# The first tile's x by long runs into free buffers, and the last P4 behind P3 in two banks

**Profile.** The page is one execution under the profiler, slowest core; times in us unless marked ns, Lnnn a source line. Parts: engine busy times, 40 slices in busy tenths (PEclk is TensorE's granted clock), DMA queues, the critical chain, the costliest instruction groups (busy, mean ns, idle before and its releaser), DMA issues.

```text
span 1249.8 us, 15689 instructions; the slowest of 8 cores (1246.1 to 1249.8 us)
## 1 busy us (share of the span) xinstructions
PE 1232.3 (99%) x5738; PEld 997.3 (80%) x5738; DVE 695.6 (56%) x717; ACT 288.2 (23%) x436; POOL 493.3 (39%) x354
## 2 busy tenths in 40 slices
PE   7999999999999999999999999999999999999997
PEld 6887767888888777788888867688888876778886
DVE  5539566743535856654524767674534396565213
ACT  2120424311122133321112123332111202332110
POOL 6435033653343422363352523343454161334540
PEclk9899999999999999999999999999999999999999
DMA  8132132432543142241341204114333320113411
GB/s 242 44 92 68 50 109 79 117 119 69 142 128 101 35 129 73 68 136 68 116 154 68 102 34 135 68 69 142 127 101 101 121 82 7 62 68 113 157 68 68
DMA packets 29866, 119.68 MB, mean 96 GB/s; under 512 B 2528, under 2 KB 8928, under 8 KB 18784
## 3 DMA queue, kind: packets, MB, share of 16 engines
q1 hardware_dynamic: 29792, 118.68, 30.0%
HBM read 110.28 MB, written 8.39 MB: 95 GB/s over the span
## 4 chain that ended last, share of the span: by engine, by line
PE 94%; DVE 2%; DVEq 2%; issue 1%; POOL 0%; DMA 0%; ACT 0%; POOLq 0%; SPq 0%; ACTq 0%
PE psD L281 80%; PE psD L350 5%; PE psN L379 3%; PE psS L364 3%; PE psO L390 1%; PE psS L445 1%; PE psD L476 0%; PE psN L468 0%; POOL sumx L1104 0%; DVEq L571 0%; DVE xn L677 0%; DMA xn<-xin 0%; DVEq L581 0%; DVE tbuf L570 0%; DVE xn L669 0%
## 5 line engine op out<-in xcount | busy, mean ns | idle before, releaser
L281 PE MATMUL psD<-tbuf,wslot 128*128 128x256 f32 x2176 | 493.0, 382 | 2.5 <-DVE pbuf L558 1.1
L281 PEld LDWEIGHTS psD<-tbuf,wslot 128*128 128x128 f32 x2176 | 413.3, 191 | 74.8 <-issue 19.1
L1090 POOL TENSOR_TENSOR wslot<-wslot 128x512 f32<-128x512 f32 x84 | 117.3, 1397 | 689.7 <-DMA wslot<-w_all 689.7
L1092 POOL TENSOR_TENSOR wslot<-wslot 128x512 f32<-128x512 f32 x84 | 124.9, 1486 | 12.6 <-issue 0.9
L1096 POOL TENSOR_TENSOR wslot<-wslot 128x512 f32<-128x512 f32 x84 | 121.1, 1442 | 11.9
L1094 POOL TENSOR_TENSOR wslot<-wslot 128x512 f32<-128x512 f32 x84 | 124.3, 1480 | 0.0
L281 PE MATMUL psD<-xkr,wslot 128*128 128x256 f32 x512 | 116.0, 382 | 0.0
L281 PE MATMUL psD<-xry,wslot 128*128 128x256 f32 x512 | 115.3, 381 | 0.0
L281 PEld LDWEIGHTS psD<-xkr,wslot 128*128 128x128 f32 x512 | 96.0, 190 | 24.2 <-issue 11.8
L281 PE MATMUL psD<-qbuf,wslot 128*128 128x256 f32 x512 | 113.8, 379 | 0.0
L281 PE MATMUL psD<-kact,wslot 128*128 128x256 f32 x512 | 113.8, 379 | 0.0
(11 more groups left out here) (149 smaller groups left out, 1030.8 us busy)
## 6 DMA issues: line engine op xcount, KB each, us to landing
wslot<-w_all SPq DMA_DIRECT2D x86, 1024.0 KB, 7.5
xry<-xin SPq DMA_DIRECT2D x4, 2048.0 KB, 16.6
xn<-xin SPq DMA_DIRECT2D x3, 2048.0 KB, 17.4
yout<-xry SPq DMA_DIRECT2D x8, 512.0 KB, 11.3
yout<-xry SPq DMA_DIRECT2D x16, 256.0 KB, 10.2
wslot<-w_all SPq DMA_DIRECT2D x4, 512.0 KB, 8.0
xn<-xin SPq DMA_DIRECT2D x8, 136.0 KB, 3.9
xn<-xin SPq DMA_DIRECT2D x8, 128.0 KB, 6.0
```

The costliest lines, as they stand in the source:

```text
L281: mm = e.matmul(ps[:, 256 * i:256 * i + 256], slot[:, 512 * quad + 128 * c:512 * quad + 128 * c + 128], rhs[:, c, :], start=(first and i = ...
L1090: e.tensor_tensor(s1, a21, a22, op=ALU.add)
L1092: e.tensor_tensor(s2, s1, a11, op=ALU.subtract).then_inc(s_s12, 1)
```

**Starting point.**

| | before |
|---|---|
| time, median of 3 runs | 1250.74 us (lowest 1250.0) |
| time of the profiled execution | 1251.3 us |
| its span, slowest core (core 3) | 1249.8 us |
| spans of the 8 cores | 1246.1 to 1249.8 us |
| PE (TensorE matmul) busy | 1232.3 us, 99% |
| PEld (weight load) busy | 997.3 us, 80% |
| DVE (VectorE) busy | 695.6 us, 56% |
| POOL (GpSimd) busy | 493.3 us, 39% |
| ACT (ScalarE) busy | 288.2 us, 23% |
| moved by DMA | 119.68 MB, mean 96 GB/s |

**Reference program.**

```python
xn = layernorm(x, axis=-1)                    # x: (4, 4096, 1024), eps 1e-5, no weights
# attention: 16 heads of 64, 4 key/value heads, window of 16, ALiBi slopes
q, k, v = xn @ wq.T, xn @ wk.T, xn @ wv.T
q, k = rmsnorm(q) * q_norm_w, rmsnorm(k) * k_norm_w
attn = softmax(q @ k.T / 8 + bias)            # -inf outside the window
a = (attn @ v) @ wo.T
# feed-forward: x_prev is xn one token back
xr = mu_r * xn + (1 - mu_r) * x_prev
xk = mu_k * xn + (1 - mu_k) * x_prev
f = sigmoid(xr @ W_r.T) * (square(relu(xk @ W_k.T)) @ W_v.T)
return x + a + f
```

**Modification.** In the host's layout, xin now holds for each partition the 8 chunks of a piece of tokens one behind the other. The first tile's two parts are loaded by two transfers of 4 chunks each, into xry and xkr, which have no other use yet; ScalarE, VectorE and GpSimd read x there, and the centring writes into xn. VectorE sums part 0, GpSimd part 1. VectorE centres and scales half of the chunks at a time; the first half of part 0 is scaled before the second half is centred, and T1 (chunks 0 to 3) stands ahead of the centring of chunks 4 to 7 of part 1. The first halo products stand ahead of P2 and write to psS. ScalarE has one small Square ahead of the first chunk. At the end, unit W1 of the last tile runs P3 ahead of P4; P4 writes to the two banks of psS, half a unit in each, and VectorE multiplies these halves by the gate and adds them to the output by themselves, with two stores more.

```diff
-    xin = nc.dram_tensor("xin", [D, CORE_T + HALO], F32, kind="ExternalInput").ap()
+    xin = nc.dram_tensor("xin", [128, NCH * (CORE_T + HALO)], F32, kind="ExternalInput").ap()
...
+
+    XSTAGE = [xry, xkr]
...
         for h, (lo, n) in enumerate(PARTS):
-            for ci in range(NCH):
-                e.dma_start(out=xnc(ci, lo, n), in_=xin3[:, ci, lo:lo + n]).then_inc(s_x0[h][ci], 16)
-                if h == 0 and ci == 0:
-                    e.dma_start(out=vec[:, :], in_=c_vec[:, :]).then_inc(s_vec, 16)
+            for i in range(2):
+                e.dma_start(out=XSTAGE[h][:, 4 * n * i:4 * n * i + 4 * n],
+                            in_=xin[:, NCH * lo + 4 * n * i:NCH * lo + 4 * n * i + 4 * n]).then_inc(s_x0[h][i], 16)
+            if h == 0:
+                e.dma_start(out=vec[:, :], in_=c_vec[:, :]).then_inc(s_vec, 16)
         for n in range(2):
             e.dma_start(out=wslots[n][:, 0:1024], in_=w_all[128 * n:128 * n + 128, 0:1024]).then_inc(s_wa, 16)
         for n in range(2):
...
+            if tt == 0:
+                for (lo, n), skip in zip(PARTS, (HALO, 0)):
+                    e.dma_start(out=xry3[:, :, lo + skip - HALO:lo + n - HALO],
+                                in_=x_piece(lo, n)[:, :, skip:n]).then_inc(s_xres, 8 * 2)
+            else:
+                e.dma_start(out=xry3, in_=x_tile(tt)).then_inc(s_xres, 16)
...
                 st = slice(4 + 2 * w, 6 + 2 * w)
+                first = 256 if tt + 1 == NT and w == 1 else 0
                 e.wait_ge(s_post, 10 * tt + 5 + 3 * w)
-                e.dma_start(out=yout3[:, st, cols], in_=xry3[:, st, :]).then_inc(s_y, 16)
+                e.dma_start(out=yout3[:, st, TILE * tt + first:TILE * tt + TILE],
+                            in_=xry3[:, st, first:TILE]).then_inc(s_y, 16)
...
+        for i in range(2):
+            e.wait_ge(s_post, 10 * NT + i + 1)
+            e.dma_start(out=yout3[:, 6 + i, TILE * (NT - 1):TILE * (NT - 1) + 256],
+                        in_=xry3[:, 6 + i, 0:256]).then_inc(s_y, 16)
...
+        def p4_last(tt, j):
+            e.wait_ge(s_mask, NSTEP * tt + NSTEP)
+            e.wait_ge(s_t, 4 * (5 * tt + PROD[j]) + 4)
+            t4 = tparts(tt, PROD[j])[3]
+            for i, pos in enumerate(LOADS[j]):
+                slot = wslots[(NLOAD * tt + pos) % 4]
+                for c in range(4):
+                    mm = e.matmul(psS[:, 512 * i:512 * i + 256],
+                                  slot[:, 512 * QA22 + 128 * c:512 * QA22 + 128 * c + 128], t4[:, c, :],
+                                  start=(c == 0), stop=(c == 3))
+                mm.then_inc(s_tail, 1)
+
...
                 e.wait_ge(s_xsq, NCH * h + ci + 1)
                 e.matmul(PART_PS[h][1], onesd[:, :], sqparts[h][:, n * ci:n * ci + n],
                          start=(ci == 0), stop=(ci == NCH - 1))
-            e.wait_ge(s_sumx, h + 1)
+            e.wait_ge((s_sumx0, s_sumx1)[h], 1)
             e.matmul(PART_PS[h][0], onesd[:, :], sumx[:, lo:lo + n], start=True, stop=True).then_inc(s_stat, 1)
 
         front(0, KQ)
         for tt in range(NT):
             if tt == 0:
-                p2(tt, KQ)
 
                 slot = wslots[0]
-                e.wait_ge(s_bhd, 1)
+                e.wait_ge(s_xn, 2)
                 for i, (quad, rhs) in enumerate(((QA11, xn3[:, 0:4, 0:HALO]), (QA12, xn3[:, 4:8, 0:HALO]))):
                     for c in range(4):
-                        e.matmul(psN[:, 0:HALO], slot[:, 512 * quad + 128 * c:512 * quad + 128 * c + 128],
+                        e.matmul(psS[:, 0:HALO], slot[:, 512 * quad + 128 * c:512 * quad + 128 * c + 128],
                                  rhs[:, c, :], start=(i == 0 and c == 0), stop=(i == 1 and c == 3))
+                p2(tt, KQ)
+                e.wait_ge(s_bhd, 1)
                 e.wait_ge(s_s12, 1)
                 for i, (quad, rhs) in enumerate(((QS1, xn3[:, 0:4, 0:HALO]), (QA22, v3(bhd, HALO)))):
                     for c in range(4):
...
+                if tt + 1 < NT or j != W1:
+                    p4(tt, j)
+                    p3(tt, j)
+                else:
+                    p3(tt, j)
+                    p4_last(tt, j)
...
         e.memset(ones32[:, :], 1.0).then_inc(s_init, 1)
+        (l0, n0), (l1, n1) = PARTS
+        x0, x1 = (v3(XSTAGE[h][:, 0:NCH * n], n) for h, (_, n) in enumerate(PARTS))
+        acc = v3(ksq[:, 0:2 * n0], n0)
+        e.wait_ge(s_x0[0][0], 16)
+        e.tensor_tensor(acc, x0[:, 0:2, :], x0[:, 2:4, :], op=ALU.add)
+        for i in range(2, 4):
+            e.wait_ge(s_x0[0][1], 16)
+            e.drain()
+            e.tensor_tensor(acc, acc, x0[:, 2 * i:2 * i + 2, :], op=ALU.add)
+        e.drain()
+        e.tensor_tensor(sumx[:, 0:n0], acc[:, 0], acc[:, 1], op=ALU.add).then_inc(s_sumx0, 1)
         e.wait_ge(s_vec, 16)
-        (l0, n0), (l1, n1) = PARTS
+
+        def centre_first(h, c0, c1):
+            lo, n = PARTS[h]
+            e.tensor_tensor(xn3[:, c0:c1, lo:lo + n], (x0, x1)[h][:, c0:c1, :], bcast(PART_PS[h][0], c1 - c0),
+                            op=ALU.subtract)
+
         ln_variance(1, PART_PS[0][1], 0, n0)
-        ln_centre(0, 4, PART_PS[0][0], 0, n0)
-        ln_centre(4, 8, PART_PS[0][0], 0, n0)
+        centre_first(0, 0, 4)
         ln_reciprocal(1, 0, n0)
         e.drain()
         ln_scale(0, 4, 0, n0).then_inc(s_xn, 1)
+        centre_first(0, 4, 8)
+        e.drain()
+        ln_scale(4, 8, 0, n0).then_inc(s_xn, 1)
         ln_variance(2, PART_PS[1][1], l1, TT)
-        ln_scale(4, 8, 0, n0).then_inc(s_xn, 1)
-        ln_centre(0, 8, PART_PS[1][0], l1, TT)
+        centre_first(1, 0, 4)
         e.drain()
         e.tensor_tensor(v3(bhd, HALO), xn3[:, 4:8, 0:HALO], xn3[:, 0:4, 0:HALO], op=ALU.subtract).then_inc(s_bhd, 1)
         ln_reciprocal(2, l1, TT)
         e.drain()
-        ln_scale(0, 8, l1, TT)
+        ln_scale(0, 4, l1, TT)
         e.drain()
-        t12(0, XN)
+        raw, (t1, t2, _, _) = RAW[XN], tparts(0, XN)
+        e.tensor_tensor(t1, raw[:, 0:4, 256:512], raw[:, 0:4, 0:256], op=ALU.subtract).then_inc(s_t, 1)
+        centre_first(1, 4, 8)
+        e.drain()
+        ln_scale(4, 8, l1, TT)
+        e.drain()
+        e.tensor_tensor(t2, raw[:, 4:8, 256:512], t1, op=ALU.subtract).then_inc(s_t, 1)
         t3(0, XN)
         t4(0, XN)
 
...
+        for i in range(2):
+            st = 6 + i
+            e.wait_ge(s_tail, i + 1)
+            e.tensor_tensor(ct3[:, 2 + i, 0:256], psS[:, 512 * i:512 * i + 256], xkr3[:, st, 0:256], op=ALU.mult)
+            e.drain()
+            e.tensor_tensor(xry3[:, st, 0:256], xry3[:, st, 0:256], ct3[:, 2 + i, 0:256], op=ALU.add).then_inc(s_post, 1)
...
-            e.wait_ge(s_p4, NU * tt + j + 1)
+            if tt + 1 == NT and j == W1:
+
+                e.wait_ge(s_c22, NU * tt + j + 1)
+            else:
+                e.wait_ge(s_p4, NU * tt + j + 1)
...
+        e.wait_ge(s_init, 1)
+        e.activation(qstd[:, 0:32], ones32[:, :], AF.Square)
         for h, (lo, n) in enumerate(PARTS):
             for ci in range(NCH):
-                e.wait_ge(s_x0[h][ci], 16)
-                e.activation(sqparts[h][:, n * ci:n * ci + n], xnc(ci, lo, n), AF.Square).then_inc(s_xsq, 1)
-                if h == 1 and ci == 1:
+                e.wait_ge(s_x0[h][ci // 4], 16)
+                e.activation(sqparts[h][:, n * ci:n * ci + n], XSTAGE[h][:, n * ci:n * ci + n], AF.Square).then_inc(s_xsq, 1)
+                if h == 1 and ci == 2:
                     ln_square(1, PART_PS[0][0], 0, PARTS[0][1])
                 elif h == 1 and ci == 4:
                     ln_std(1, 0, PARTS[0][1])
...
+        lo, n = PARTS[1]
+        acc, x1 = v3(u2bufs[0], n), v3(XSTAGE[1][:, 0:NCH * n], n)
+        e.wait_ge(s_x0[1][0], 16)
+        e.tensor_tensor(acc, x1[:, 0:2, :], x1[:, 2:4, :], op=ALU.add)
+        for i in range(2, 4):
+            e.wait_ge(s_x0[1][1], 16)
+            e.drain()
+            e.tensor_tensor(acc, acc, x1[:, 2 * i:2 * i + 2, :], op=ALU.add)
+        e.drain()
+        e.tensor_tensor(sumx[:, lo:lo + n], acc[:, 0], acc[:, 1], op=ALU.add).then_inc(s_sumx1, 1)
         e.wait_ge(s_wa, 32)
...
+        x3 = xcore.reshape(NCH, 128, CORE_T + HALO).transpose(1, 0, 2)
+        cuts = [0, HALO + 256] + [HALO + TILE * t for t in range(1, NT + 1)]
+        xcore = np.concatenate([x3[:, :, a:b].reshape(128, -1) for a, b in zip(cuts[:-1], cuts[1:])], axis=1)
```

More of the change, by code:

```diff
@@ L155, in build_program @@
     s_const, s_vec, s_init, s_x = sem("const"), sem("vec"), sem("init"), sem("x")
-    s_x0 = [[sem("x0h%dc%d" % (h, i)) for i in range(NCH)] for h in range(2)]
-    s_wa, s_sumx = sem("wa"), sem("sumx")
+    s_x0 = [[sem("x0h%dc%d" % (h, i)) for i in range(2)] for h in range(2)]
+    s_wa, s_sumx0, s_sumx1 = sem("wa"), sem("sumx0"), sem("sumx1")
     s_w = [sem("w0"), sem("w1"), sem("w2"), sem("w3")]
@@ L175, in build_program @@
     s_kact, s_r = sem("kact"), sem("r")
-    s_xres, s_post, s_y = sem("xres"), sem("post"), sem("y")
```

(36 more changed lines are left out.)

**Effect.** The edit hardly moved the run time (-0.35%).

The changed kernel is 0.35% faster: the ratio of its runs to those of before is 0.9965, 95% interval 0.9953 to 0.9977. Of 1250.7 us that is 4.4 us (2.9 to 5.9). The median of all its 7 runs is 1247.55 us, of before 1250.72 us. A few runs on either side, in which the cores of one die show a lower clock, are left out of the ratio, though not of the medians.

What follows compares the result with a forecast made beforehand. With TensorE busy for 99% of the span, only the two ends could gain: 5 us at the start plus 2 us at the end, 7 us in sum, giving 1243.8 us, between 1241 and 1248.5 us.

Steps and rivals of the forecast that it cites:

- the largest term of the start: Loading part 0 of x: at about 300 GB/s it lands near 6.5 us, bringing the mean 3.2 us earlier.
- The end: Behind the last P7: P3 in P4's place lets VectorE's queue end near 1245 us, a gain of 2 us.
- The start: Before P5: earlier x and half the centring gone start P5 near 26.7 us instead of 31.82, a gain of 5 us.
- the failed term: In the start, the mean of x was to come near 9 us, 3.2 us earlier.
- the halved centring: Ahead of the scaling that releases the first product, half of the centring goes, 1.24 us.
- between the first P5 and the last product nothing moves: Middle of the kernel: TensorE is busy for 99% of the span, so the change moves almost nothing there.
- The way to a slower kernel that was named: Weights land later behind large transfers, GpSimd's weight sums hold P5 until about 34 us; with no end gain, 1253 us.

Runs made afterwards that it cites:

- the kernel with both cures: The changed kernel with GpSimd's first weight sums held until part 0 is scaled and ten idle matmuls, not four, ahead of the squares; ratio 0.9937 to the kernel before.

**Why the prediction was right, and where it fell short.**

The forecast was 1243.8 us, a gain of 7 us, with a range of 1241 to 1248.5 us; the kernel gained 4.4 us (ratio 0.9965, interval 0.9953 to 0.9977). The direction and the places were right, and the range held. Both ends of the program count, since TensorE is busy for 99% of the span between them. But the largest term of the start, x landing sooner, did not come, and gains that the forecast had not named stood in for part of it. To that extent the range held by luck.

**The end: right.** The forecast took 2 us from running P3 in P4's place, with VectorE's last queue ending at 1245 us. With the new end alone the kernel took 0.9980 of the time before, 2.5 us less. VectorE's queue went from 11.8 to 9.5 us (forecast 9.6), and the last, smaller stores gave another 0.4 us, which the forecast had left out.

**The start: the failed term.** The forecast had part 0 of x landed near 6.5 us, the mean of x near 9 us (3.2 us earlier), the first product 6 us behind that, and P5, the product that needs both parts of x, another 11.5 us later, near 26.7 us on every core, 5 us earlier. (15 and 11.5 make 26.5; its sum uses 11.7.) With the new start alone the kernel took 0.9977 of the time before, 2.9 us less, and in the changed kernel P5 started at 28.5 to 33.5 us. The step that failed is the mean of x "near 9 us". It came at 12.1 to 15.1 us, where before it had come at 12.1 to 13.2: averaged over the cores 0.5 us later and not 3.2 us earlier. Both halves of that step were too short. The last chunks of part 0 had landed by 7.2 to 10.0 us, since from 2.25 to 9 us the queues of a core moved 217 to 266 GB/s and not 300 (before: 179 to 185), part 1 among it. And from there to the mean it took 4.3 to 5.6 us and not 2.5. The forecast had its 290 to 382 GB/s from the stretch in which weights come, and passed over two slices of 212 and 262 GB/s in the same row.

The steps behind the mean were sized well on an early core: 5.6 us from the mean to the first product and 10.9 us from there to P5. The start's gain is all from there. Averaged over the cores, the way from the mean to the first product fell from 6.8 to 5.8 us (the halved centring, forecast 1.24), from there to P5 from 12.5 to 11.1 us, and from P5 to P7 from 10.0 to 9.5 us.

**The main cause of the outcome is that the long runs did not bring the mean of x sooner (13.3 us on average, 12.8 before), and that what was won behind it was won core by core, while the slowest core sets the time.** In the profiled executions the mean of the eight spans fell by 5.4 us and the slowest by 3.5. Three things held the start back:

1. x lands unevenly. In each pair of neighbouring cores the first half lands near 5 us on one and near 7 us on the other. The forecast took one landing time for all. By the Trainium skill, "HBM Reference", section "Specifications (TRN2)", the two cores of a domain share its bandwidth. The trace agrees as far as the pairs go, with 4.96 us against 7.27 us on cores 0 and 1; that sharing is the cause is not shown.
2. On early cores the mean waited for TensorE, not for x or its sum: with TensorE kept busy until x landed, they had the mean at 10.6 to 10.9 us in place of 12.1 to 12.6.
3. On two late cores GpSimd's sums of weights got ahead of VectorE's scaling by 0.11 us. Each scaling of part 0 took 2.3 us in place of 1.29, P5 waited 1.11 us for T1, and TensorE's granted clock was at 0.50, the level of 1.2 GHz, from 35 to 37 us. These cores reached P7 at 43.2 and 43.3 us, no earlier than the slowest of before, and ended last. It doesn't take a late x: with the new start alone, three cores had the first scaling at 2.1 to 2.2 us in this way, and on two of them x had landed early.

Removing the third alone (GpSimd waits until part 0 is scaled) moved P5 on the late cores to 30.1 to 30.5 us; the time, 0.9952 of that before, is not clear of the changed kernel's. Nor is it with the second alone removed (0.9954). Removing both together took the kernel to 0.9937 of the time before, 7.9 us less than before, with an interval (0.9924 to 0.9950) just apart from the changed kernel's. So these two together cost about 3.5 us, more than the missing 2.6. The first was not removed by itself: with x loaded in 8 transfers a part the landing was even (mean at 11.1 to 11.9 us on all cores), but SyncE came to issue the weights only at 9.1 us, and the first product waited for weights until 20.3 us on the slowest core. What the unequal landing costs alone stays open.

**What the forecast had not named.** It took long runs to be what brings x sooner. The last squares of part 0 could start at 9.2 to 10.5 us before; its second half had landed by 7.2 to 10.0 us after, on late cores hardly sooner, and with runs of 1 KB in the same free buffers the mean came sooner than with long ones. What few transfers give, and it did not count, is the issue of the weights at 3.9 us and not at 9.0 us: weights issued at 9.1 us held the first product in the kernel with 8 transfers a part. And the granted clock: before, four cores had their first product at a clock of down to 0.50 (5.31 to 5.38 us in place of 3.69), and all eight cores had a clock below 1.00 between 30 and 38 us, while after only cores 1 and 5 had. That is part of the start's gain, but was not measured by itself.

It also held that between the first P5 and the last product nothing moves. The change moves little there, but the cores differ: from P7 to VectorE's last queue they take 1190.0 to 1192.5 us, before as after, in part by the same contest of VectorE and GpSimd in the first tile's attention (a wait of TensorE of 0.6 to 1.2 us on some cores). Of the slowest cores, the one of before (core 3) took 1192.5 us there and the one after (core 1) 1191.3, so 1.1 of the 3.5 us by which the slowest span fell lie there, and nothing shows that the change brought them.

**The way to a slower kernel that was named**, late weights behind the large transfers, didn't come: no core of the changed kernel has its first product held by weights.

**What to carry to other kernels.**

When a change shortens a start on eight cores, forecast the slowest core and not the typical one: cores that load at the same moment need not get their data at the same time (5 and 7 us here), and the time is that of the slowest. When a chain on VectorE gets shorter or later, look at which GpSimd instruction now starts just ahead of it: 0.1 us of order cost 1 us each time here, and one wait more on the engine with slack gave the 1 us back. Expect the slowest span to swing from execution to execution: the changed kernel's went from 1243.2 to 1246.3 us. And count what an issuing queue has in front of the next need: sixteen small loads cost nothing for what they loaded here, and still held the weights behind them.

**What the runs showed of the hardware.**

- In five profiled kernels with two large transfers a part, exactly one core of each pair (0,1), (2,3), (4,5), (6,7) started its squares 1.5 us or more behind the other; which one changed from kernel to kernel. With 8 transfers a part all started between 3.2 and 3.8 us.
- VectorE's scaling with two SBUF inputs took 1.29 us or 2.30 us, by which of it and a GpSimd sum started first; a centring with one input in PSUM took 1.27 us beside such a sum.
- The same counts for small instructions: a VectorE scaling of 128x32 took 0.25 to 0.40 us on some cores and 0.95 to 1.36 us on others, where a GpSimd sum of weights had begun 0.36 us or less ahead of it or at most 0.05 us behind it.
- The first product (16 matmuls) took 3.69 us at a granted clock of 1.00 and 5.31 to 5.38 us where the clock was at 0.50 for part of it. In the kernel before, that befell four of eight cores.
- At the start, TensorE's weight loads took 312 to 337 ns at the median on seven cores of the changed kernel in place of 190, and the passes over the squares 549 to 661 ns in place of 392, while the granted clock of that stretch reads 1.00. Keeping TensorE busy ahead of them cures this on early cores. In the kernel with both cures, one core had passes of 657 ns and loads of 332 ns where its clock reads 0.50. So the slow passes look like TensorE at its lower level with the clock misread; that the reading is wrong is not shown. The Trainium skill, "TensorE: Matmul & The Clock Gate", section "Seeing it yourself", warns that recorded clock events have been unreliable on this chip, which would fit.
